# Attention and FFN in one kernel: fixed positions for attention steps, values and ones in one operand, and another place for transposes

### Which function is being tuned?

```python
x = x + LN(attn(LN(x)))     # 16 x 2048 x 1024, LN over the last axis, no scale or shift
x = x + LN(ffn(LN(x)))

attn: 16 heads of 64, 4 key/value heads; q and k are divided by their norms, then rotated (rope);
      causal window of 512: mask = (cols <= rows) & (cols > rows - 512)
      softmax(q k^T / 8) v, heads joined, times Wproj^T
ffn:  relu(x w1 + b1) w2 + b2, width 4096
```

### What was edited?

Each slot has ten fixed positions, and step s of a half sits at one of five of them, however many steps the tile has; values follow at the end of a later position. The FFN eighths take other positions, and lag by five slots. A slot of VR now has 512 columns: values and ones side by side, so that one matmul over 128 output rows gives values and row sums of a head; the sums of head 0 land in rows 64 to 127 and those of head 1 in rows 0 to 63, so logarithm, product and copy of values each become two instructions. E has four buffers for three. The transposes of q go to positions 7 and 9, the projection to 5 and 6, the third normalisation's statistics to 8 and its transposes to position 0 of the next slot.

```diff
...
 POSITIONS = 10
-F_POS = (0, 1, 2, 4, 5, 7, 8, 9)
-F_LAG = 6
+F_POS = (1, 2, 3, 4, 5, 6, 8, 9)
+F_LAG = 5
 W2_SLOT = 10
 NF = NTILES * 8
...
 STEP0 = [sum(steps_of(j) for j in range(i)) for i in range(NTILES + 1)]
-def positions_at(i, s):
-    n = steps_of(i)
-    return [p for p in range(POSITIONS) if p * n // POSITIONS == s]
+def step_at(i, p):
+    n = len(chunks_of(i)) if i < NTILES else 0
+    return p // 5 * n + p % 5 if p % 5 < n else None
 def is_masked(i, s):
...
     i = k // 2
     return STEP0[i] + (steps_of(i) // 2) * (k % 2 + 1)
+TILE_OF = [i for i in range(NTILES) for _ in range(steps_of(i))]
+FIRST = [s % len(chunks_of(i)) == 0 for i in range(NTILES) for s in range(steps_of(i))]
+VALUES_AT = [POSITIONS * i + p + (2 if p % 5 == 0 else 1)
+             for i in range(NTILES) for p in range(POSITIONS) if step_at(i, p) is not None]
+ENDED_AT = {VALUES_AT[half_end(k) - 1] + 1: k for k in range(2 * NTILES)}
 MASKS = [0]
 for _i in range(NTILES):
...
         lnT = sb("lnT", [128, D], BF16, first)
         qT = [sb(f"qT{p}", [128, D], BF16, first) for p in range(2)]
         KT = sb("KT", [128, 6 * 256], BF16, first)
-        VR = sb("VR", [128, 6 * 256], BF16, first)
-        E = [sb(f"E{p}", [128, 1024], BF16, first) for p in range(3)]
+        VR = sb("VR", [128, 6 * 512], BF16, first)
+        E = [sb(f"E{p}", [128, 1024], BF16, first) for p in range(4)]
         rs = [sb(f"rs{p}", [128, 512], F32, first) for p in range(2)]
         yT = [sb(f"yT{p}", [128, D], BF16, first) for p in range(2)]
         masks = sb("masks", [128, 256], BF16, first)
-        ones = sb("ones", [128, 64], BF16, first)
         first.close()
         w2 = sb("w2", [128, 32768], BF16)
...
             ln1_out(1)
             for i in range(4):
                 w1_part(i)
-            for i in range(NTILES + 2):
-                if 2 <= i <= NTILES + 1:
-                    ln3_out(i - 2)
+            for i in range(NTILES + 1):
                 if i + 2 < NTILES:
                     ln1_out(i + 2)
...
                     w2_part(1)
                 if 1 <= i <= NTILES:
                     x1_add(i - 1)
+                    ln3_out(i - 1)
                 if i == NTILES:
                     e.wait_ge(S["p_pj"], 2 * NTILES)
...
                                    start=True, stop=True)
                 ins.then_inc(S["p_s"], 1)
-            def attend(i, s):
+            def attend(n):
+                i = TILE_OF[n]
+                s = n - STEP0[i]
                 ch = chunks_of(i)
                 half, c = s // len(ch), s % len(ch)
                 j = ch[c]
-                n = STEP0[i] + s
                 if is_masked(i, s):
                     e.wait_ge(S["v_mask"], MASKS[n + 1])
                 else:
                     e.wait_ge(S["a_exp"], n + 1)
                 if c == 0 and 2 * i + half > 0:
                     e.wait_ge(S["v_y"], 2 * i + half)
                 for h in range(2):
-                    g = 2 * half + h
-                    e.matmul(YS[h * 64:(h + 1) * 64, 0:512],
-                             VR[:, (j % 6) * 256 + g * 64:(j % 6) * 256 + g * 64 + 64],
-                             E[n % 3][:, h * 512:(h + 1) * 512],
-                             start=(c == 0), stop=(c == len(ch) - 1), tile_position=(0, h * 64))
-                for h in range(2):
-                    ins = e.matmul(YS[h * 64:(h + 1) * 64, 512:1024], ones[:, :],
-                                   E[n % 3][:, h * 512:(h + 1) * 512],
-                                   start=(c == 0), stop=(c == len(ch) - 1), tile_position=(0, h * 64))
+                    o = (j % 6) * 512 + (2 * half + h) * 128
+                    ins = e.matmul(YS[:, h * 512:(h + 1) * 512], VR[:, o:o + 128],
+                                   E[n % 4][:, h * 512:(h + 1) * 512],
+                                   start=(c == 0), stop=(c == len(ch) - 1))
                 ins.then_inc(S["p_av"], 1)
             def proj(j, half):
...
                         kv(j)
                     if p in (2, 3):
                         q(j, p - 2)
-                if p in (6, 7) and 1 <= i <= NTILES:
-                    proj(i - 1, p - 6)
-                if p == 6 and 2 <= i <= NTILES + 1:
-                    t3_out(i - 2, max(8 * (i - F_LAG) + 5, 0))
-                if p in (8, 9) and j < NTILES:
-                    t2(j, p - 8)
+                if p == 0 and 2 <= i <= NTILES + 1:
+                    t3_out(i - 2, max(8 * (i - F_LAG), 0))
+                if p in (5, 6) and 1 <= i <= NTILES:
+                    proj(i - 1, p - 5)
+                if p in (7, 9) and j < NTILES:
+                    t2(j, (p - 7) // 2)
                 f = f_of(i, p)
                 if f is not None:
-                    ffn1(f, min(max(i - 2 + int(p > 6), 0), NTILES))
+                    ffn1(f, min(i - 1, NTILES))
             e.wait_ge(S["d_c"], 48)
             e.wait_ge(S["d_wkv"], 16)
...
             e.wait_ge(S["v_const"], 1)
             t2(0, 0)
             t2(0, 1)
-            for i in range(NTILES):
-                for s in range(steps_of(i)):
-                    scores(i, s)
-                    for p in positions_at(i, s):
-                        piece(i, p)
-                    if s > 0:
-                        attend(i, s - 1)
-                    elif i > 0:
-                        attend(i - 1, steps_of(i - 1) - 1)
-            attend(NTILES - 1, steps_of(NTILES - 1) - 1)
-            for i in range(NTILES, NTILES + F_LAG):
+            n = 0
+            for i in range(NTILES + F_LAG):
                 for p in range(POSITIONS):
+                    s = step_at(i, p)
+                    if s is not None:
+                        scores(i, s)
                     piece(i, p)
+                    while n < len(VALUES_AT) and VALUES_AT[n] == POSITIONS * i + p:
+                        attend(n)
+                        n += 1
             e.wait_ge(S["d_w2"], 64)
...
             def exps(i, s):
                 n = STEP0[i] + s
                 e.wait_ge(S["p_s"], n + 1)
-                if n >= 3:
-                    e.wait_ge(S["p_av"], n - 2)
-                e.activation(E[n % 3][:, :], SS[:, :], AF.Exp, scale=0.125).then_inc(S["a_exp"], 1)
+                if n >= 4:
+                    e.wait_ge(S["p_av"], n - 3)
+                e.activation(E[n % 4][:, :], SS[:, :], AF.Exp, scale=0.125).then_inc(S["a_exp"], 1)
             def recips(k):
                 e.wait_ge(S["p_av"], half_end(k))
                 if k >= 2:
                     e.wait_ge(S["v_y"], k - 1)
-                e.activation(rs[k % 2][:], YS[:, 512:1024], AF.Ln)
+                e.activation(rs[k % 2][0:64, :], YS[64:128, 0:512], AF.Ln)
+                e.activation(rs[k % 2][64:128, :], YS[0:64, 512:1024], AF.Ln)
                 e.drain()
                 e.activation(rs[k % 2][:], rs[k % 2][:], AF.Exp, scale=-1.0).then_inc(S["a_r"], 1)
...
             def piece(i, p):
                 j = i + 1
-                if p == 1 and 2 <= i <= NTILES + 1:
-                    rstd_of(3, i - 2)
                 if j < NTILES:
                     if p in (1, 2, 3):
                         squares(j, p - 1)
...
                         norms(j)
                 if p == 3 and i + 2 < NTILES:
                     rstd_of(1, i + 2)
-                if p == 8 and 1 <= i <= NTILES:
+                if p == 7 and 1 <= i <= NTILES:
                     rstd_of(2, i - 1)
                 f = f_of(i, p)
                 if f is not None:
                     relu(f)
+                if p == 9 and 1 <= i <= NTILES:
+                    rstd_of(3, i - 1)
             e.wait_ge(S["v_const"], 1)
             rstd_of(1, 0)
...
                 squares(0, part)
             norms(0)
             e.wait_ge(S["d_c"], 48)
-            for i in range(NTILES):
-                n = steps_of(i)
-                for s in range(n):
-                    exps(i, s)
-                    for p in positions_at(i, s):
-                        piece(i, p)
-                    if s == 0 and i > 0:
-                        recips(2 * i - 1)
-                    if s == n // 2:
-                        recips(2 * i)
-            recips(2 * NTILES - 1)
-            for i in range(NTILES, NTILES + F_LAG):
+            for i in range(NTILES + F_LAG):
                 for p in range(POSITIONS):
+                    s = step_at(i, p)
+                    if s is not None:
+                        exps(i, s)
+                    if POSITIONS * i + p in ENDED_AT:
+                        recips(ENDED_AT[POSITIONS * i + p])
                     piece(i, p)
             for j in range(NTILES):
                 rstd_of(4, j)
...
                 e.wait_ge(S["a_sq"], 3 * j + 1)
                 e.wait_ge(S["p_kv"], j + 1)
-                o = (j % 6) * 256
-                e.tensor_copy(VR[:, o:o + 256], DK[:, 256:512])
+                slot = VR[:, (j % 6) * 512:(j % 6) * 512 + 512].rearrange("p (u w) -> p u w", u=2)
```

(52 more changed lines are left out.)

### Where does the old version spend its time?

One profiled execution on the slowest core, in us unless ns is written; L12 is line 12 of the kernel. 1 busy time (PEld: TensorE's weight loads), 2 busy tenths in 40 slices (PEclk: granted clock), 3 DMA queues, 4 the chain that ended last, 5 costly groups with the idle time before them and its releaser, 6 DMA issues.

```text
span 1665.6 us, 24001 instructions; the slowest of 8 cores (1662.0 to 1665.6 us)
## 1 busy us (share of the span) xinstructions
PE 1519.2 (91%) x7888; PEld 628.9 (38%) x7888; DVE 756.5 (45%) x1426; ACT 641.5 (39%) x1081; POOL 129.3 (8%) x132
## 2 busy tenths in 40 slices
PE   2567789999999989999999999997999999999998
PEld 0222233333333333333333333333444444444443
DVE  2566655556555465555555555421023333333333
ACT  1235455555555545556555565552410000000000
POOL 2011110110011111110010110010000000000000
PEclk8688999999999999999999999998999999999999
DMA  9952112214434353212122221157265345534521
GB/s 186 166 109 72 38 52 92 87 64 102 115 103 126 89 113 103 89 65 77 64 77 92 73 75 66 51 177 240 102 202 177 109 151 179 178 103 154 176 78 50
DMA packets 36791, 184.12 MB, mean 111 GB/s; under 512 B 4112, under 2 KB 4128, under 8 KB 33216
## 3 DMA queue, kind: packets, MB, share of 16 engines
q1 hardware_dynamic: 32400, 117.98, 20.6%
q0 software_dynamic: 4272, 64.60, 16.9%
HBM read 138.00 MB, written 75.50 MB: 128 GB/s over the span
## 4 chain that ended last, share of the span: by engine, by line
PE 71%; DVE 11%; issue 5%; ACTq 4%; ACT 3%; DMA 3%; DVEq 2%; POOL 0%; SPq 0%; POOLq 0%
PE FB L444 17%; PE YS L504 13%; PE SS L504 13%; PE DQ L360 7%; PE YS L402 4%; PE SS L383 3%; PE DK L350 3%; PE DQ L421 3%; ACTq L514 3%; PE YS L407 2%; PE DQ L444 2%; DVE sb_qn L648 2%; DMA sb_wq<-wq 2%; DVE sb_xr L710 2%; ACT sb_E L539 2%
## 5 line engine op out<-in xcount | busy, mean ns | idle before, releaser
L444 PE MATMUL FB<-sb_ln3T,sb_w 128*128 128x512 bf16 x1856 | 440.0, 380 | 4.5 <-ACT sb_hst L555 1.6
L539 ACT ACTIVATE sb_E<-SS 128x1024 bf16<-128x1024 f32 x280 | 285.6, 1020 | 119.8 <-PE SS L383 119.5
L555 ACT ACTIVATE sb_hst<-FB,sb_b1f 128x512 bf16<-128x512 f32 x232 | 159.4, 687 | 286.4 <-PE FB L444 275.6
L444 PEld LDWEIGHTS FB<-sb_ln3T,sb_w 128*128 128x128 bf16 x1856 | 173.6, 98 | 210.2 <-issue 22.8
L513 ACT ACTIVATE sb_st<-sb_st,sb_epsc 128x1 f32<-128x1 f32 x128 | 36.9, 288 | 446.9 <-DVE sb_st L786 425.7
L360 PE MATMUL DQ<-sb_wq,sb_lnT 128*128 128x512 bf16 x512 | 123.6, 386 | 9.1 <-DMA sb_wq<-wq 9.1
L402 PE MATMUL YS<-sb_E,sb_VR 128*64 128x512 bf16 x560 | 115.4, 407 | 16.0 <-DVE sb_yT L688 16.0
L678 DVE TENSOR_TENSOR sb_E<-sb_E,sb_masks 128x1024 bf16<-128x1024 bf16 x112 | 77.1, 689 | 106.1 <-ACT sb_E L539 104.8
L638 DVE TENSOR_REDUCE sb_st<-sb_sq 128x8 f32<-128x512 bf16 (+1 forms) x96 | 57.0, 594 | 148.1 <-ACT sb_sq L526 148.1
L383 PE MATMUL SS<-sb_qT,sb_KT 64*128 64x512 bf16 x560 | 110.9, 392 | 11.1 <-ACT sb_E L539 11.1
L781 DVE TENSOR_TENSOR sb_w<-SS,sb_w 128x512 f32<-128x512 f32 x32 | 22.1, 691 | 197.7 <-PE SS L504 113.7
(11 more groups left out here) (78 smaller groups left out, 1531.5 us busy)
## 6 DMA issues: line engine op xcount, KB each, us to landing
hs<-sb_hst SPq DMA_DIRECT2D x64, 512.0 KB, 3.7
sb_xa<-x SPq DMA_DIRECT2D x32, 512.0 KB, 6.2
sb_xr<-x SPq DMA_DIRECT2D x32, 512.0 KB, 7.0
x1s<-sb_xr SPq DMA_DIRECT2D x32, 512.0 KB, 2.7
sb_hb<-hs POOLq DMA_DIRECT2D x4, 4096.0 KB, 17.6
sb_w<-hs POOLq DMA_DIRECT2D x4, 4096.0 KB, 17.5
sb_w<-x1s SPq DMA_DIRECT2D x32, 512.0 KB, 4.6
y<-sb_w SPq DMA_DIRECT2D x32, 512.0 KB, 3.0
```

The lines of the kernel that those rows point to most:

```text
L444: ins = e.matmul(f_bank(f)[:, :], w1[:, off:off + 128], ln3T[sup % 2][:, c * 512:(c + 1) * 512], start=(c == 0), stop=(c == 7))
L539: e.activation(E[n % 3][:, :], SS[:, :], AF.Exp, scale=0.125).then_inc(S["a_exp"], 1)
L555: e.activation(hst[b % 2][:, (f % 4) * 512:(f % 4) * 512 + 512], f_bank(f)[:, :], AF.Relu, bias=b1f[:, m:m + 1]).then_inc(S["a_f"], 1)
```

### How fast was the old version?

| what | value |
|---|---|
| median of 3 runs | 1667.34 us (1667.15 to 1669.84) |
| profiled execution, its own time | 1667.18 us |
| its span on the slowest core | 1665.6 us |
| TensorE busy | 1519.2 us, 91% |
| VectorE busy | 756.5 us, 45% |
| ScalarE busy | 641.5 us, 39% |
| GpSimd busy | 129.3 us, 8% |
| TensorE busy from 300 to 500 us / 600 to 700 us | 96.21 and 95.91 / 92.26 us in each 100 us |
| granted TensorE clock 0 to 100 / 100 to 200 / 300 to 1100 us | 0.78 / 0.88 / 1.00 of full speed |

### What was predicted before the run?

TensorE was taken to bound the attention stage, at 35.2 us for a slot of ten steps. The sum was 1667 - 36 - 55 - 7 + 85 = 1654 us, between 1625 and 1685, with chances 0.58 faster, 0.12 same, 0.30 slower.

### Did it help?

Change in run time: +0.73%.

The changed kernel took 1681.45 us (median of 4 runs, 1680.4 to 1682.98) against 1668.59 us for the kernel before beside it: a ratio of 1.0073, with a 95% interval of 1.0049 to 1.0096. It is slower, by about 13 us.

What follows compares the result with a forecast made beforehand.

Steps and rivals of the forecast that it cites:

- the saving: Attention steps on TensorE: values and ones in one operand save 0.13 us a step, 280 steps, 36 us.
- old waits that go: TensorE: most of the 39.0 us wait of q's later transposes and part of smaller waits go, about 55 us.
- new waits: Third normalisation's transposes at the next slot's start, normalisation and reciprocals: 2.5 to 2.8 us a slot, 85 us given back.
- strongest way to a slower end: Chain from projection to third normalisation's transposes comes out 1.5 us longer in each of 28 slots: 1696 us.
- FFN lag of five: Takes 13.9 us of FFN from the tail into an early slot that idles: about 7 us saved.
- pairs of 64-column matmuls already overlapped: Values and ones of a step: two full matmuls do not halve the time, 0.43 us replaces 0.56.
- The rival: Each half's two logarithms and two products bind the slot: slot above 34.8 us, kernel above 1668 us; no chance given.

### Why was the prediction wrong?

The prediction was 1654 us, 13 us faster; the kernel got 13 us slower. What makes it slow is one place: the third normalisation's transposes stand at position 0 of the slot right behind the chain that makes their input, and TensorE waits there, 49.1 us in all. With the transposes one slot later, and nothing else changed against a kernel that has the same lag of six, the time falls by 49.1 us (1690.99 to 1641.85 us). The trace of the kernel with the lag of six has 48.1 us of waits at that place. That the two numbers meet so closely is in part chance: ahead of the second stage all waits of TensorE together fell by 39.5 us, since others grew, and its time outside them by 7.6 us. Against the changed kernel, with its lag of five, the gain is 39.6 us.

The forecast had that wait in its sum, nearly at its size. The step that failed is the saving: it took 36 us off for the one operand, and TensorE's time outside its waits fell by 16.2 us.

The chain can be followed through the engines of the changed kernel, in one slot, from the second half of the projection to the transposes:

```profile
838.92 1.90 PE L427 MATMUL DQ<-sb_wp,sb_yT 128*128 128x512 bf16 x8
...
840.92 0.70 DVE L703 BATCH_NORM_STATS2 sb_st<-DQ 128x6 f32<-128x512 f32 x1
...
843.23 1.02 ACT L542 ACTIVATE sb_E<-SS 128x1024 bf16<-128x1024 f32 x1
...
844.13 0.29 ACT L516 ACTIVATE sb_st<-sb_st,sb_epsc 128x1 f32<-128x1 f32 x1
...
845.59 0.74 DVE L714 SCALAR_TENSOR_TENSOR sb_xr<-DQ,sb_st,sb_xr 128x512 f32<-128x512 f32 x1
846.50 1.11 POOL L287 TENSOR_SCALAR sb_xr<-sb_xr,sb_st 128x1024 f32<-128x1024 f32 x1 [14.65 <-DVE sb_xr L714]
...
847.78 0.69 DVE L601 BATCH_NORM_STATS2 sb_st<-sb_xr 128x6 f32<-128x512 f32 x1 [1.46 <-POOL sb_xr L287]
...
849.53 0.42 DVE L673 COPY sb_qT<-DQ 128x512 bf16<-128x512 bf16 x1
...
849.88 0.69 ACT L559 ACTIVATE sb_hst<-FB,sb_b1f 128x512 bf16<-128x512 f32 x1 [0.98 <-PE FB L450]
...
850.47 0.28 ACT L516 ACTIVATE sb_st<-sb_st,sb_epsc 128x1 f32<-128x1 f32 x1
...
851.25 1.19 POOL L294 TENSOR_SCALAR sb_ln<-sb_xr,sb_st 128x1024 bf16<-128x1024 f32 x1 [3.64 <-ACT sb_st L518]
```

The projection ends at about 840.65 us (its start and eight times 0.216 us) and the transposes begin at 852.70: 12.1 us, of which TensorE filled 10.0 with matmuls. Twice the chain stands behind work of others in an engine's order, an exp at 843.23 and a relu at 849.88, and once it holds up others: the copy of q at 849.53 has waited for the statistics. The Trainium skill, "PSUM — Partial Sum Buffer", section "Engine vs sequencer instructions", says that the queues of ScalarE, VectorE and GpSimd are strictly first in, first out; the trace agrees: the transposes that this copy reads began at 847.65 and took 0.40 us, and it began more than a microsecond after them, behind the statistics, which had waited 1.46 us for GpSimd.

Term by term:

- The forecast took off 55 us for old waits that go. The size is right: four waits of the kernel before, for the copy of q (39.0 us) and these three, were 79.1 us together, and are 20.6 us after.

```profile
PE YS L402 <- DVE sb_yT L688: 16.0, 28, 2.4
...
PE DK L350 <- DVE sb_lnT L624: 13.0, 11, 2.3
PE SS L383 <- ACT sb_E L539: 11.1, 11, 4.8
```

  Part of this only moved, however: in the changed kernel the next tile's first transposes wait 23.5 us for the same copy of q, where the kernel before has no such wait. They are counted among the new waits.
- The forecast added 85 us for new waits. The size is nearly right: from the first projection of k and v to the second stage, all listed idle time of TensorE rose from 121.3 to 152.4 us, by 31.1; with 58.5 us gone, some 90 came. The mechanism was the one named (this chain was also the forecast's strongest way to a slower end). In a full slot (ten attention steps) the chain takes 12.1 us against 10.0 us of matmuls, where the forecast had 10 against 8.5, and the new waits are 2.3 us against 2.5 to 2.8. That the sum came out is partly luck: it was the price of a full slot for every slot, but the 18 full slots hold only 33 of the 90 us, 29.0 of them at these transposes. Of the rest about half is waits that the forecast had not named, those 23.5 us above all.
- The forecast took off 7 us for the FFN lag of five. That is right in size: with a lag of six and nothing else changed the second stage starts at 1236.4 us against 1230.3. The tail of the changed kernel does not show it against the kernel before: the transposes stall there three times, for 2.25, 2.48 and 5.26 us, and the clock granted in it is lower (0.93 against 0.97 of full speed).
- The forecast took off 0.13 us a step, 36 us in 280 steps, for one operand for values and ones. This step failed. It set 0.43 us for two full matmuls against 0.56 us from the values to the scores; but the change of shape to the scores stays, and that stretch still takes 0.53 us. What went is mainly the change at the entry. A slot of ten steps shows 0.97 us, so 0.097 us a step and 27 us in 280. And not all of that arrived: TensorE's time outside its waits fell by only 16.2 us ahead of the second stage (1077.0 to 1060.8).
- The forecast had nothing for the clock, and waits cost clock as well. In the tail of the changed kernel it can be seen group by group:

```profile
1158.23 1.01 PE L436 MATMUL FB<-sb_ident,sb_ln 128*128 128x128 bf16 x8 [5.26 <-POOL sb_ln L294]
1160.29 3.57 PE L450 MATMUL FB<-sb_ln3T,sb_w 128*128 128x512 bf16 x8 [1.05 <-DVE sb_ln3T L720]
1163.66 2.34 PE L450 MATMUL DQ<-sb_ln3T,sb_w 128*128 128x512 bf16 x8
1165.84 1.89 PE L450 MATMUL FB<-sb_ln3T,sb_w 128*128 128x512 bf16 x8
```

  The stall of 5.26 us is followed by a group that takes 3.57 us where 1.89 is usual; the clock granted from 1160.29 to 1163.66 us is 0.50 of full speed, the lower of TensorE's two levels, 1.2 GHz. By stretches (us from the start and length, then busy us and number of instructions of TensorE, its weight loads, VectorE, ScalarE and GpSimd, then the granted clock, DMA share and GB/s), eight full slots, the slots where the second sequence begins and the tail, first before the change and then after:

```profile
220.16:501.94 281.78, 271.21 (x1522) 106.52 (x1521) 150.25 (x301) 165.57 (x265) 29.88 (x28) 1.00 0.32 87
501.94:700.61 198.67, 185.09 (x1023) 75.88 (x1021) 108.63 (x221) 104.15 (x180) 22.86 (x22) 1.00 0.39 101
...
1054.10:1215.63 161.53, 148.93 (x737) 62.75 (x736) 33.21 (x66) 71.85 (x111) 10.69 (x12) 0.97 0.42 143
```

```profile
225.83:507.97 282.14, 263.47 (x1363) 110.19 (x1361) 164.45 (x329) 176.13 (x280) 29.89 (x28) 1.00 0.32 90
507.97:713.05 205.08, 185.50 (x942) 79.75 (x941) 117.68 (x239) 112.81 (x193) 22.86 (x22) 0.98 0.37 98
...
1065.57:1230.29 164.72, 140.42 (x633) 58.99 (x631) 36.23 (x69) 69.77 (x106) 9.51 (x11) 0.93 0.37 132
```

  At a clock of 1.00 in both kernels the saving arrived whole: TensorE's busy time in the eight full slots fell from 271.2 to 263.5 us, 0.97 us a slot. Where the second sequence begins it rose by 0.4 us, although 40 steps should save 3.9. In the tail it fell by 8.5 us, although the FFN work that left and 20 steps make 15.8. So 4.3 and 7.3 us are missing, about the 11 us between 27 and 16.2. From the granted clock and the length of these stretches I estimate that the lower clock costs some 4 us (0.02 of 205.1) and 7 us (0.07 of 164.7, less 0.03 of 161.5) more than before. That covers the gap, but no run changed the clock alone.

That the pairs of 64-column matmuls already overlapped, so that halving their number halves nothing, was right: 0.24 us between the starts of two such pairs before, 0.43 us for the two full ones. With the entry, and up to the scores, the block went from 0.65 to 0.53 us, nearly all of it the change of shape at the entry. The Trainium skill, "TensorEngine Tiling (Array Packing)", section "Key Properties", says that a change of tiling mode drains the engine; the trace agrees, with about 0.1 us at each change (0.53 us from the two values matmuls to the scores, where two dense ones take 0.43).

So the forecast was a difference of 13 us between terms of 98 and 85 us. Three errors of about 10 us were enough to turn it: 9 us in the size of the operand's saving, 11 us that the clock most likely took, and 8 us in the waits (a rise of 31.1 us, where 85 less 55 and 7 is 23).

The rival, that the two logarithms and two products of a half bind, is not what slowed the changed kernel: TensorE waits there 15.3 us for the product, against 16.0 before. It does bind in the old order: with the one operand put alone into the kernel before, that wait was 50.8 us and the kernel took 1694.71 us. What the fixed positions and the fourth buffer of E are worth by themselves was not tried.

### What carries over to other kernels?

Where engines run in program order, a consumer's place needs slack against the longest chain of its input, counted with the work of others that stands before it in each engine's order: here the chain took 12.1 us against 10.0 us of matmuls in a full slot, and in the tail, with less work around it, it stalled TensorE for up to 5.26 us. One slot later cost one slot of FFN lag (6 to 10 us) and gave 49. When a tuned pipeline is full, price a change as work taken off, waits removed, waits made and the lower clock behind them, and treat a forecast that is a small difference of large terms as open in sign. A saving on the busiest engine that lengthens a chain on others can be a loss until the order gives that chain room.

### What did the runs show of the hardware?

A logarithm over 64 partitions and 512 elements takes ScalarE 0.59 us (at 842.98 us with the one operand alone in the old order), and a product over 64 partitions VectorE 0.69 us (two in 1.39): no less than the same widths over 128 partitions took in the kernel before (means of 592 and 688 ns), so splitting by partitions doubled them. In the tail both kernels have one stall of TensorE for a relu (8.8 us before, 9.6 us after). ScalarE itself waits there for the transfer that empties the relu's output buffer (up to 8.9 us before, 11.5 us after); why that transfer is late was not tried.
